# Mask flags branched on ahead of slot 0, and one more 48x512 product behind each first chunk, in a cross-attention kernel on one core

## The chip, the core and the metric

The kernel runs on one core of a Trainium2 chip. The metric is device time in microseconds (us) of one execution, as the median over runs. The profile shows the engines PE (TensorE), DVE (VectorE), ACT (ScalarE), POOL (GpSimd), and SP, the sync engine, which here only issues loads and stores. PEld is PE's weight load, and a q behind an engine's name (SPq, ACTq) marks its issuing of loads.

## What is computed

Eight sequences of 256 rows attend to eight contexts of 1601 rows. There are 32 query heads and 8 key/value heads of width 8, so four query heads share one key/value head:

```python
q = hidden_state @ Wq + bq                    # (8, 256, 256)
k = encoder_hidden_state @ Wk + bk            # (8, 1601, 64)
v = encoder_hidden_state @ Wv + bv
...
scores = jnp.einsum('bkgld,bksd->bkgls', q, k) * scale
scores = scores + encoder_attention_mask[:, :, None, :, :]
attn = jax.nn.softmax(scores, axis=-1)
out = jnp.einsum('bkgls,bksd->bkgld', attn, v)
...
out = out @ Wo + bo
x = out + hidden_state
return (x - mu) * jax.lax.rsqrt(var + EPS) * gamma + beta
```

The mask is an input of 8 x 256 x 1601 floats. In the inputs used here all of it is zero, which the kernel does not know beforehand.

## The kernel before

The work is cut into 32 pairs: a batch times two key/value heads (u = 0 and 1). Q and K are split into three bf16 parts each, laid out as 48 rows, so that one bf16 product of 48 rows gives a score of float32 accuracy; head u stands on partitions 64u to 64u + 47 of `q_op[p]` and `k_op[p]`, p = 0 to 3. A pair needs two passes over its scores. The first, of 32 chunks (2 row tiles, 4 query groups, 4 quarters of the context), finds the maximum of each row: PE writes two products of 401 columns into one of the two PSUM tiles PM, and DVE reduces them into `peaks`. The 32 maxima are reduced to `neg_max` (`reduce_pair`), split into three bf16 parts by POOL (`split_max`), turned by PE (`turn_max`), copied by DVE (`turn_rows`) and loaded by POOL as three more rows into `q_op` (`load_max`). The second pass then has the maximum subtracted inside the product: score tiles of 128 x 512 in the three banks PX, exponentials on ACT into `probs`, products with V into the bank PO.

The order of all engines' work from slot 0 on is written out by hand, one string of letters per pair (`ORDER`: E a score tile with its exponential, M a chunk of the pass over maxima, A and B the halves of the product with V). Slot s does the second pass of pair s and the maxima of the pairs behind it. Ahead of slot 0 the 32 chunks of pair 0 and the first 8 of pair 1 (`FIRST_LEAD`, run.lead) are done by loops of their own.

If any mask value is not zero, PE adds the mask through identity products; if all are zero, these are left out. So PE's program from slot 0 on is there twice, and `flag` says which one runs. Before, the flag is made like this: ACT loads the whole mask in 16 pieces of 128 x 1601 into five places of `probs` (`scan_load`, lines 763 to 767) and sums the absolute values of each (`scan`, line 771); it sums the 16 sums (line 850), POOL adds over the partitions (`raise_flag`, lines 1008 to 1012), and PE reads the result, waits on it and branches (line 722). Since the 40 chunks ahead of slot 0 are done before that is known, they add the mask always, on DVE: `first_chunk` (line 870) is a fused add of PM and `mask_sb` with a running maximum. Its two products belong to one head and two quarters, so both use the same 48 partitions.

SP loads in program order: x and the context of batch 0 (`load_x`), half a mask (`load_mask`; the other half goes through POOL), Q and K rows of pair 0 (`load_first`, with head 1's K rows through ACT, `load_first_k`, line 361), then pairs 1 and 2 (`load_slot`, lines 398 and 406), the inputs of batch 1, the turned mask, pair 3.

The wait ahead of slot 0 on PE, and ACT's scan:

```python
pe.wait_ge(flag_done, 1)
go(pe)
any_mask = pe.value_load(flag[0:1, 0:1].bitcast(I32))
...
for n in range(SCANS):
    scan(n)
    if n + SCAN_RING < SCANS:
        scan_load(n + SCAN_RING)
```

Of the kernel before, what the change touches and what calls it, by code (L numbers as in the profile page):

```python
# [60 lines left out]
SCANS = 16  # L61
SCAN = LT * S * B // SCANS
SCAN_RING = 5
# [8 lines left out]


def first_chunk_of(k):

    return k // 16, k // 4 % 4, k // 2 % 2, k % 2
# [84 lines left out]
class Run:  # L161
# [5 lines left out]
    def __init__(self, px, pm):  # L167
        self.px, self.pm, self.e, self.px_use, self.pm_use, self.named = px, pm, 0, {}, {}, {}
# [8 lines left out]

PROJECTION = [("Q", 0), ("Q", 1), ("KV", 0), ("KV", 1), ("KV", 2), ("KV", 3), ("VT", 0), ("VT", 1)]


def build(nc, xT, xN, ctxT, maskN, maskT, mask_flat, wq, bq, wkv, bkv, wo, bo, gamma, beta, out):
    ctx = ExitStack()
    with ctx:
# [19 lines left out]
        warm = sb("warm", [P, LT])  # L203
# [19 lines left out]
        masked = sb("masked", [P, 2, 2, MB + 1], BF16)  # L223
# [5 lines left out]

        abs_sum = sb("abs_sum", [P, SCANS])  # L230
        abs_copy = sb("abs_copy", [P, SCANS])
        abs_total = sb("abs_total", [P, 1])
        flag = sb("flag", [P, 1])
# [28 lines left out]
        scan_loaded = [sem(f"scan_loaded{t}") for t in range(SCAN_RING)]  # L262
# [18 lines left out]
        flag_done = sem("flag_done")  # L281
# [7 lines left out]
        run = Run(len(PROJECTION), 0)  # L289
        FIRST_LEAD = run.lead  # L290
        run.pm = MCH + FIRST_LEAD
# [65 lines left out]
        def load_first_k(eng, u):  # L357

            for row, _, n in reversed(TERM_GROUPS):
                eng.wait_ge(k_split, 4 + PART_STEP[n - 1])  # L360
                eng.dma_start(k_op[0][TILE * u + row:TILE * u + row + n * HD, :], k_part[64 + u * HD:64 + (u + 1) * HD, 0:n, :])\
                    .then_inc(slot_loaded[0], 16)
# [3 lines left out]
        def _(sp):  # L366
# [23 lines left out]
            def load_slot(b, p):  # L390
                for row, qpart, n in TERM_GROUPS:

                    sp.wait_ge(q_split, 4 * b + PART_STEP[qpart])
                    for u in range(2):
                        src = (2 * p + u) * HD
                        for half in range(2):
# [3 lines left out]
                              .then_inc(slot_loaded[p], 16)  # L400
                for row, _, n in reversed(TERM_GROUPS):

                    sp.wait_ge(k_split, 8 * b + 4 + PART_STEP[n - 1])
                    for u in range(2):
                        src = 64 + (2 * p + u) * HD
                        sp.dma_start(k_op[p][TILE * u + row:TILE * u + row + n * HD, :], k_part[src:src + HD, 0:n, :])\
                          .then_inc(slot_loaded[p], 16)

# [11 lines left out]
            def load_first():  # L420

                sp.wait_ge(pads_ready[0], 1)
                for row, qpart, n in TERM_GROUPS:
                    sp.wait_ge(q_split, PART_STEP[qpart])
                    for u in range(2):
                        for half in range(2):
                            a = (half * KVH + u) * HD
# [712 lines left out]
```

## Time and profile before

| | us |
|---|---|
| median of 3 runs | 1140.19 (1137.87 to 1141.13) |
| the profiled execution | 1141.85 |
| its span, first to last instruction | 1139.8 |
| PE busy | 1084.6 (95%) |
| DVE busy | 993.4 (87%) |
| ACT busy | 971.5 (85%) |
| POOL busy | 259.3 (23%) |
| mean granted clock of PE | 0.962 |

Busy time is given as the profile has it: matmuls are pipelined and their ends are modelled, so a busy PE need not be at its peak. The granted clock is 1.00 at 2.4 GHz and 0.50 at 1.2 GHz. Times within the trace count from the span's start. A row of an engine in order of time gives the start, the duration, engine, source line, operation, output and inputs, and in brackets how long the engine had been idle before it and what released it.

### The profile page before, as it was taken

How to read it: one execution, taken by the hardware profiler on the slowest of the kernel's cores; microseconds unless marked ns; L12 is line 12 of the kernel's file. 1: busy time of each engine (PE TensorE's matmuls, PEld its weight loads, DVE VectorE, ACT ScalarE, POOL GpSimd, SP SyncE). 2: the span in 40 equal slices, each digit the busy share in tenths (PEclk: the TensorE clock that was granted, in tenths of full speed). 3: DMA queues.
4: the chain of work that ended last, by engine and by line, in shares of the span. 5: the costliest groups of instructions: out<-in, count | busy, mean ns of one | idle time of the engine just before them, and what ended most of it. 6: DMA issues, size and time to landing. Idle time of an engine off the chain costs nothing.

```text
span 1139.8 us, 27308 instructions
## 1 busy us (share of the span) xinstructions
PE 1084.6 (95%) x10920; PEld 368.7 (32%) x10920; DVE 993.4 (87%) x1216; ACT 971.5 (85%) x1850; POOL 259.3 (23%) x442
## 2 busy tenths in 40 slices
PE   3869999999999999999999999999999999998995
PEld 1112333333333333333333333333333333332332
DVE  5878999989999999989999999999999899999901
ACT  3547899978998889978998889988999789988894
POOL 3000411135101531035101341025211351012000
PEclk8558999999999999999999999999999999999997
DMA  8960024111521024210331024210241113210000
GB/s 287 348 183 2 9 61 119 49 44 19 153 53 44 17 49 124 52 49 15 109 99 43 15 49 124 52 45 18 56 123 49 45 19 87 52 45 20 3 2 11
DMA packets 50161, 78.16 MB, mean 69 GB/s; under 512 B 8616, under 2 KB 42416, under 8 KB 50032
## 3 DMA queue, kind: packets, MB, share of 16 engines
q1 hardware_dynamic: 43304, 55.08, 18.8%
q10 hardware_dynamic: 3528, 14.32, 3.7%
q0 software_dynamic: 3200, 6.98, 1.8%
q8 instruction: 88, 1.44, 0.5%
q14 instruction: 41, 0.34, 0.1%
HBM read 57.71 MB, written 2.10 MB: 52 GB/s over the span
## 4 chain that ended last, share of the span: by engine, by line
PE 85%; DVE 5%; DMA 4%; issue 4%; ACT 2%; ACTq 0%; POOL 0%; POOLq 0%; DVEq 0%
PE PO L603 37%; PE PX L595 19%; PE PM L540 19%; PE PX L523 4%; DVE peaks L888 4%; DMA probs<-in_mask_flat 3%; PE PX L645 1%; PE PX L512 1%; PE PX L624 1%; ACT probs L807 1%; DMA bkv_sb<-in_bkv 1%; PE PX L534 1%; ACT probs L771 1%; PE PM L577 0%; PE PX L635 0%
## 5 line engine op out<-in xcount | busy, mean ns | idle before, releaser
L888 DVE TENSOR_REDUCE peaks<-PM 128x2 f32<-128x802 f32 x984 | 916.8, 986 | 65.6 <-PE PM L540 58.2
L807 ACT ACTIVATE probs<-PX 128x512 f32<-128x512 f32 (+1 forms) x1664 | 886.3, 595 | 66.3 <-PE PX L595 60.3
L603 PE MATMUL PO<-probs,v_op 128*32 128x256 f32 x6656 | 518.1, 391 | 0.2
L540 PE MATMUL PM<-k_op,q_op 48*128 48x401 bf16 x2048 | 378.4, 346 | 26.5 <-DMA k_op<-k_part 11.1
L595 PE MATMUL PX<-q_op,k_op 51*128 51x512 bf16 (+1 forms) x1664 | 348.3, 386 | 7.9 <-POOL flag L1012 7.6
L603 PEld LDWEIGHTS PO<-probs,v_op 128*32 128x32 f32 x6656 | 139.0, 108 | 223.3 <-issue 156.0
L540 PEld LDWEIGHTS PM<-k_op,q_op 48*128 48x128 bf16 x2048 | 102.5, 94 | 271.4 <-DVE peaks L888 109.1
L595 PEld LDWEIGHTS PX<-q_op,k_op 51*128 51x128 bf16 (+1 forms) x1664 | 115.2, 95 | 192.8 <-ACT probs L807 164.8
L1003 POOL TENSOR_TENSOR att<-oq_sb,recip 128x128 f32<-128x128 f32 x32 | 12.8, 400 | 425.3 <-DVE recip L919 425.3
L973 POOL CAST max_part<-neg_max 128x16 bf16<-128x16 f32 x32 | 6.3, 196 | 263.5 <-DVE neg_max L879 263.5
L991 POOL DMA_DIRECT2D q_op<-max_rows x64 | 38.6, 605 | 66.9 <-DVE max_rows L913 66.9
L523 PE MATMUL PX<-ctxT_sb,wkv_sb 128*128 128x400 f32 (+1 forms) x128 | 50.8, 523 | 1.7 <-DMA bkv_sb<-in_bkv 1.7
L870 DVE CUSTOM_DVE_ANT_1 masked<-PM,mask_sb 128x802 bf16<-128x802 f32 x40 | 38.3, 991 | 7.7 <-issue 5.4
L771 ACT ACTIVATE probs<-probs 128x1601 f32<-128x1601 f32 x16 | 24.6, 1538 | 22.9 <-DMA probs<-in_mask_flat 16.6
L919 DVE RECIPROCAL recip<-oq_sb 128x16 f32<-128x16 f32 x32 | 7.8, 244 | 36.7 <-ACT oq_sb L783 36.7
L742 ACT ACTIVATE vk_f<-PX,bkv_sb 128x400 f32<-128x400 f32 (+1 forms) x32 | 19.0, 594 | 19.9 <-PE PX L523 19.9
L523 PEld LDWEIGHTS PX<-ctxT_sb,wkv_sb 128*128 128x128 f32 x128 | 21.9, 189 | 18.5 <-ACT probs L807 4.8
L308 POOL TENSOR_TENSOR vk_f<-vk_f,k_part 64x800 f32<-64x800 f32 (+1 forms) x14 | 23.9, 1706 | 1.1
L512 PE MATMUL PX<-xT_sb,wq_sb 128*64 128x256 f32 x128 | 18.6, 418 | 5.6 <-DMA bq_sb<-in_bq 5.6
L313 POOL TENSOR_TENSOR k_part<-vk_f,k_part 64x800 bf16<-64x800 f32 (+1 forms) x14 | 22.4, 1603 | 1.1
L996 POOL COPY v_op<-v_all 128x208 f32<-128x208 f32 x33 | 13.1, 400 | 33.2 <-issue 25.7
L787 ACT ACTIVATE y_sb<-PX 128x512 f32<-128x512 f32 x7 | 4.2, 597 | 16.5 <-PE PX L645 16.5
(72 smaller groups left out, 333.9 us busy)
## 6 DMA issues: line engine op xcount, KB each, us to landing
probs<-in_mask_flat ACTq DMA_DIRECT2D x16, 800.5 KB, 11.9
ctxT_sb<-in_ctxT SPq DMA_DIRECT2D x24, 400.0 KB, 5.9
maskT_sb<-in_maskT SPq DMA_DIRECT2D x8, 896.0 KB, 6.8
mask_sb<-in_maskN POOLq DMA_DIRECT2D x8, 800.5 KB, 6.5
mask_sb<-in_maskN SPq DMA_DIRECT2D x8, 800.5 KB, 4.5
maskT_sb<-in_maskT SPq DMA_DIRECT2D x8, 640.0 KB
k_op<-k_part SPq DMA_DIRECT2D x63, 75.0 KB
ctxT_sb<-in_ctxT SPq DMA_DIRECT2D x8, 401.0 KB, 8.2
```

Of the source, the lines that this page charges most:

```text
L308: ops.tensor_tensor(src, src, part[:, 0, :], ALU.subtract).then_inc(step, 1)
L313: ops.tensor_tensor(part[:, 2, :], src, part[:, 1, :], ALU.subtract).then_inc(step, 1)
L512: last = nc.tensor.matmul(bank[half * KVH * HD:(half + 1) * KVH * HD, 0:L], lhsT=wq_sb[:, kt, 2 * half + k, :], rhs=xT_sb[:, kt, :], start ...
L523: last = nc.tensor.matmul(bank[:, 0:n], lhsT=wkv_sb[:, kt, :], rhs=ctxT_sb[:, kt, c * MB:c * MB + n], start=kt == 0, stop=kt == KT - 1)
L540: return nc.tensor.matmul(out, lhsT=q_op[p][TILE * u:TILE * u + PAD, col:col + P], rhs=k_op[p][TILE * u:TILE * u + PAD, s0:s0 + MB + 1], s ...
L595: nc.tensor.matmul(bank[0:n, :], lhsT=k_op[p][TILE * u:TILE * u + ROWS, st * P:st * P + n], rhs=q_op[p][TILE * u:TILE * u + ROWS, half * H ...
L603: last = nc.tensor.matmul(PO[32 * j:32 * j + VW, 0:L], lhsT=v_op[p][0:n, st, j % 2, w:w + VW], rhs=probs[0:n, ring, j, a:a + L], start=st ...
L771: nc.scalar.activation(scan_place(n), scan_place(n), ACT.Abs, accum_out=abs_sum[:, n:n + 1])\
L807: nc.scalar.activation(probs[0:n, (ST * p + st) % PRING, half * 2 + u, :], PX[use % 3][0:n, :], ACT.Exp).then_inc(px_taken, 1)
L870: nc.vector.tensor_tensor_reduce(out=masked[:, mod], in0=PM[mod][:, :, 0:MB + 1], in1=twice, scale=1.0, scalar=LOWEST, op0=ALU.add, op1=AL ...
L888: nc.vector.tensor_reduce(peaks[:, pair % 2, :, g, lt, c], PM[mod][:, :, 0:MB + 1], axis=AX.X, op=ALU.max)\
L991: pool.dma_start(q_op[p][TILE * u + PAD:TILE * u + ROWS, :], max_rows[u * n:(u + 1) * n, :])\
```

## The change

There are now two flags. The first tells of batch 0 alone: ACT sums the two halves of `mask_sb`, which are loaded for the kernel anyway (`scan_half`), PE multiplies the two sums by a column of ones (`sum_over_partitions`), ACT sums the result into `flag[0]` (`take_flag`), and PE branches on it before the first chunk. The second takes in the other seven batches in 14 pieces (`load_piece`, `scan_piece`, a ring of five places of its own, `pieces`), and PE branches on it behind the sixth chunk of pair 1, two chunks ahead of slot 0. The sum over POOL and the 16-piece scan are gone.

Since the first chunks now know their mask, they no longer add it on DVE: `first_chunk` on PE takes the two heads of one quarter, on partitions 0 to 47 and 64 to 111, and DVE reduces them with a plain maximum. The chunks run through the first half of the context first, so that the first 16 need K's first half alone. Behind each of the 32 chunks of pair 0 PE does one more product of 48 rows and 512 columns into PO, which nothing reads (`keep_clock`). Q's rows of head 1 go through POOL, K's rows in two halves, and SP issues ten of the pieces between the loads of pair 1. The output weights are loaded late, by SP instead of ACT, and DVE fills `k_op[2]` and `k_op[3]` before the splits instead of behind them.

```diff
-PROJECTION = [("Q", 0), ("Q", 1), ("KV", 0), ("KV", 1), ("KV", 2), ("KV", 3), ("VT", 0), ("VT", 1)]
+PROJECTION = [("Q", 0), ("Q", 1), ("KV", 0), ("KV", 1), ("KV", 2), ("KV", 3), ("FLAG", 0), ("VT", 0), ("VT", 1)]
...
+        def load_piece(eng, i):
+            if i >= PIECE_RING:
+
+                eng.wait_ge(abs_done, LT + i - PIECE_RING + 1)
+            b, t = 1 + i // LT, i % LT
+            eng.dma_start(pieces[:, i % PIECE_RING, :], maskN[b, t * P:(t + 1) * P, :])\
+                .then_inc(piece_loaded[i % PIECE_RING], 16)
...
+            def first_chunk(k, with_mask):
+
+                lt, g, c = first_chunk_of(k)
+                w = MB + c // 2
+                if k in (0, MCH // 2):
+                    pe.wait_ge(first_k_loaded[c // 2], 6 * 16)
+                if k == 0:
+                    pe.wait_ge(first_q_loaded, 6 * 16)
+                    pe.wait_ge(first_q_pool_loaded, 6 * 16)
...
+                for u in range(2):
+                    last = peak_product(PM[k % 2][:, u, 0:w], 0, u, lt, g, c, start=not with_mask, w=w)
+                last.then_inc(pm_ready, 1)
+
+            def sum_over_partitions(n, bank, use):
+
+                px_free(use)
+                pe.wait_ge(abs_done, n)
+                pe.wait_ge(ones_ready, 1)
+                nc.tensor.matmul(bank[0:1, 0:n], lhsT=ones[:], rhs=abs_sum[:, 0:n], start=True, stop=True)\
+                    .then_inc(px_ready, 1)
...
+            def keep_clock(k):
+
+                nc.tensor.matmul(PO[:], lhsT=q_op[0][0:PAD, 0:P], rhs=q_op[0][0:PAD, 0:HALF], start=True, stop=True)
+
+            def lead_chunk(k, with_mask):
+                use, flag_use = MCH + k, len(PROJECTION)
+                if k == LEAD_FLAG:
+                    sum_over_partitions(LT + PIECES, PX[flag_use % 3], flag_use)
+                if k == FIRST_TURN:
+                    turn_max(0, use % 2, use)
+                peak_chunk(0, 1, k, use % 2, use, with_mask)
...
-            pe.wait_ge(flag_done, 1)
+
+            pe.wait_ge(px_taken, PROJECTION.index(("FLAG", 0)) + 1)
             go(pe)
-            any_mask = pe.value_load(flag[0:1, 0:1].bitcast(I32))
+            first_mask = pe.value_load(flag[0:1, 0:1].bitcast(I32))
+            with pe.If(first_mask == 0):
+                first_part(False)
...
+            pe.wait_ge(px_taken, len(PROJECTION) + 1)
+            go(pe)
+            any_mask = pe.value_load(flag[0:1, 1:2].bitcast(I32))
...
                 if kind == "Q":
                     take_q(0, k, PX[n % 3], n)
+                    if k == 1:
+                        scan_half(1)
                 elif kind == "KV":
                     take_kv(k, PX[n % 3], n)
-                    if k % 2:
-                        scan_load(k // 2)
+                    if k == 3:
+                        scan_half(0)
+                        load_piece(act, 2)
+                        load_piece(act, 3)
+                    elif k > 0:
+                        load_piece(act, k - 1)
+                elif kind == "FLAG":
+                    take_flag(LT, 0, PX[n % 3], n)
```

On PE, where the projections end and the chunks of pair 0 begin, the program had this; a name behind "waits" is the semaphore, and `slot_loaded0` stands for all Q and K rows of pair 0:

```order
L534 MATMUL PX<-ident_f,vk_f 128x64 [waits px_taken]
L534 MATMUL PX<-ident_f,vk_f 128x64 x4
L534 MATMUL PX<-ident_f,vk_f 65x64
L540 MATMUL PM<-k_op,q_op 128x401 [waits slot_loaded0]
L540 MATMUL PM<-k_op,q_op 128x401 x3
```

and now has this at the same place:

```order
L638 MATMUL PX<-abs_sum,ones 1x2 [waits ones_ready,abs_done,px_taken]
L574 MATMUL PX<-ident_f,vk_f 128x64 [waits consts_ready,px_taken]
...
L574 MATMUL PX<-ident_f,vk_f 65x64
L800 TENSOR_LOAD flag [waits px_taken]
L801 COMPARE_AND_BRANCH
L580 MATMUL PM<-k_op,q_op 128x400 [waits first_q_pool_loaded,first_q_loaded,first_k_loaded0]
L580 MATMUL PM<-k_op,q_op 128x400
L744 MATMUL PO<-q_op 128x512
```

A sum, a read of the flag and a branch stand ahead of the first chunk, which waits for half of K, and one more product follows each chunk.

On PE in the chunks of pair 1, the turn of pair 0's maxima (`max_part`) stood like this, and the branch behind the last of the eight chunks:

```order
L577 MATMUL PM<-ident_b,max_part 48x128 [waits pm_taken,max_split]
L540 MATMUL PM<-k_op,q_op 128x401 [waits pm_taken]
...
L722 TENSOR_LOAD flag [waits flag_done]
L723 COMPARE_AND_BRANCH
L595 MATMUL PX<-q_op,k_op 128x512 [waits max_loaded0,px_taken]
```

and now the sum of the second flag stands ahead of the turn:

```order
L580 MATMUL PM<-k_op,q_op 128x401 [waits pm_taken]
L580 MATMUL PM<-k_op,q_op 128x401
L638 MATMUL PX<-abs_sum,ones 1x16 [waits ones_ready,abs_done,px_taken]
L607 MATMUL PM<-ident_b,max_part 48x128 [waits pm_taken,max_split]
L580 MATMUL PM<-k_op,q_op 128x401 [waits pm_taken]
```

The turn, and with it the load of the maxima, is now queued behind a wait for all 16 sums.

On SP, the loads of pair 0's K rows and pair 1's rows stood like this (`pads_ready` is DVE's fill of `k_op`):

```order
L361 DMA k_op<-k_part 8x1601 [waits k_split]
L361 DMA k_op<-k_part 16x1x1601 [waits k_split]
L361 DMA k_op<-k_part 24x1x1601 [waits k_split]
L398 DMA q_op<-q_part 24x1x512 [waits q_split,pads_ready1]
L398 DMA q_op<-q_part 24x1x512 x3
L398 DMA q_op<-q_part 16x1x512 [waits q_split]
L398 DMA q_op<-q_part 16x1x512 x3
```

and now like this, from the last K rows of pair 0 on:

```order
L385 DMA k_op<-k_part 24x1x801 [waits k_split]
L368 DMA pieces<-in_maskN 128x1601
L422 DMA q_op<-q_part 24x1x512 [waits q_split,pads_ready1]
L422 DMA q_op<-q_part 24x1x512 x3
L368 DMA pieces<-in_maskN 128x1601 [waits abs_done] x2
L422 DMA q_op<-q_part 16x1x512 [waits q_split]
L422 DMA q_op<-q_part 16x1x512 x3
L368 DMA pieces<-in_maskN 128x1601 [waits abs_done]
```

The pieces of the mask stand between the loads of pair 1, and wait for ACT's scan of an earlier piece.

## Rows read from the trace of the kernel before

**Rows 1.** Stretches: us; busy PE, PEld, DVE, ACT, POOL; granted clock; DMA share; GB/s.

```profile
20.00:30.00 10.00, 0.77 (x3) 0.40 (x4) 4.00 (x4) 4.49 (x5) 1.77 (x3) 0.50 0.81 259
...
30.00:70.00 40.00, 32.88 (x80) 5.03 (x78) 37.49 (x79) 21.90 (x30) 2.08 (x6) 0.50 1.00 332
...
77.84:93.92 16.08, 15.92 (x88) 3.63 (x90) 11.41 (x12) 10.43 (x20) 0.18 (x1) 0.50 0.13 21
...
200.00:600.00 400.00, 398.17 (x4171) 137.59 (x4168) 371.38 (x441) 361.22 (x694) 102.27 (x170) 1.00 0.24 62
```

**Rows 2.** PE in order of time: start, us, what, [idle before, releaser].

```profile
29.23 1.52 PE L540 MATMUL PM<-k_op,q_op 48*128 48x401 bf16 x4 [11.13 <-DMA k_op<-k_part]
31.27 1.76 PE L540 MATMUL PM<-k_op,q_op 48*128 48x401 bf16 x4 [0.52 <-DVE peaks L870]
...
77.84 0.58 PE L595 MATMUL PX<-q_op,k_op 51*128 51x512 bf16 x1 [7.57 <-POOL flag L1012]
...
85.48 0.52 PE L540 MATMUL PM<-k_op,q_op 48*128 48x401 bf16 x2
85.79 0.63 PE L595 MATMUL PX<-q_op,k_op 51*128 51x512 bf16 x2
86.36 1.08 PE L603 MATMUL PO<-probs,v_op 128*32 128x256 f32 x8
```

**Rows 3.** DVE in order of time, up to slot 0 and into it.

```profile
16.74 0.99 DVE L313 TENSOR_TENSOR k_part<-vk_f,k_part 64x800 bf16<-64x800 f32 x1
...
30.21 0.99 DVE L870 CUSTOM_DVE_ANT_1 masked<-PM,mask_sb 128x802 bf16<-128x802 f32 x1 [5.42 <-issue]
...
62.89 0.22 DVE L879 TENSOR_REDUCE neg_max<-peaks 128x16 f32<-128x64 f32 x1
...
66.19 0.22 DVE L913 COPY max_rows<-PM 48x128 bf16<-48x128 bf16 x1
...
78.80 6.53 DVE L888 TENSOR_REDUCE peaks<-PM 128x2 f32<-128x802 f32 x7 [7.39 <-PE PM L540]
...
93.92 9.18 DVE L888 TENSOR_REDUCE peaks<-PM 128x2 f32<-128x802 f32 x10 [0.46 <-PE PM L540]
```

**Rows 4.** SP's issues in order of time: start, us spent issuing, what, count.

```profile
3.38 0.48 SPq L375 DMA_DIRECT2D mask_sb<-in_maskN  x1
12.17 8.68 SPq L428 DMA_DIRECT2D q_op<-q_part  x12
20.89 2.46 SPq L361 DMA_DIRECT2D k_op<-k_part  x3
```

**Rows 5.** ACT in order of time: the last K eviction, issues, scans.

```profile
16.42 0.60 ACT L742 ACTIVATE vk_f<-PX,bkv_sb 128x401 f32<-128x401 f32 x1 [0.75 <-PE PX L523]
...
22.01 2.64 ACTq L767 DMA_DIRECT2D probs<-in_mask_flat  x3
24.69 1.54 ACT L771 ACTIVATE probs<-probs 128x1601 f32<-128x1601 f32 x1 [5.95 <-issue]
...
66.14 1.54 ACT L771 ACTIVATE probs<-probs 128x1601 f32<-128x1601 f32 x1 [0.66 <-DMA probs<-in_mask_flat]
```

**Rows 6.** POOL in order of time: V copies, load of the maxima, flag.

```profile
18.88 2.89 POOL L996 COPY v_op<-v_all 128x208 f32<-128x208 f32 x4 [7.53 <-ACT v_all L756]
...
66.72 1.27 POOL L991 DMA_DIRECT2D q_op<-max_rows  x2 [2.35 <-DVE max_rows L913]
76.50 0.40 POOL L1012 PARTITION_ALL_REDUCE flag<-abs_total  x1 [8.51 <-issue]
```

**Rows 7.** By line: mask halves' landing; V copies (ns min/median/max); maxima loads' landing.

```profile
DMA to landing us min/median/max: 8.3/10.6/12.9
...
L996 POOL COPY v_op<-v_all x33: 347/350/1117, 18.9 to 1044.8; 128x208 f32<-128x208 f32 x33
...
DMA to landing us min/median/max: 1.8/2.2/5.5
```

More of the change, by code:

```diff
@@ L388, in load_maskT, with load_slot_q @@
                 sp.dma_start(maskT_sb[0:REST, ST - 1, :], maskT[b, (ST - 1) * P:S, :]).then_inc(maskT_loaded[1], 16)
-            def load_slot(b, p):
-                for row, qpart, n in TERM_GROUPS:
+            def load_slot_q(b, p, groups=TERM_GROUPS):
+                for row, qpart, n in groups:
                     sp.wait_ge(q_split, 4 * b + PART_STEP[qpart])
@@ L418, in load_res @@
                 sp.dma_start(xN_sb[:], xN[b].rearrange("(t p) d -> p t d", p=P)).then_inc(res_loaded, 16)
[L420 to L427, printed above, removed]
-                            sp.dma_start(q_op[0][TILE * u + row:TILE * u + row + n * HD, half * HALF:(half + 1) * HALF],
-                                         q_part[a:a + HD, qpart:qpart + 1, :].to_broadcast([HD, n, HALF]))\
-                              .then_inc(slot_loaded[0], 16)
-                load_first_k(sp, 0)
@@ L440, in _ @@
+            load_piece(sp, 6)
+            load_slot_q(0, 1, TERM_GROUPS[1:2])
+            load_piece(sp, 7)
+            load_slot_q(0, 1, TERM_GROUPS[2:])
+            load_piece(sp, 8)
+            load_slot_k(0, 1)
+            for i in range(9, PIECES):
+                load_piece(sp, i)
+            sp.wait_ge(pads_ready[2], 1)
+            load_slot(0, 2)
             load_x(1)
+            sp.wait_ge(max_loaded[0], 32)
             load_maskT(0, 0)
             load_maskT(0, 1)
+            sp.wait_ge(pads_ready[3], 1)
@@ L444, in slot @@
+            load_slot(0, 3)
+            for dst, src in ((wo_sb, wo), (bo_sb, bo), (gamma_sb, gamma), (beta_sb, beta)):
+                sp.dma_start(dst[:], src).then_inc(out_weights_loaded, 16)
+            sp.wait_ge(first_q_loaded, 6 * 16)
+            sp.wait_ge(first_q_pool_loaded, 6 * 16)
+            for h in range(2):
+                sp.wait_ge(first_k_loaded[h], 6 * 16)
+            sp.sem_inc(slot_loaded[0], LOADS)
             def slot(s):
                 b, p = s.b, s.p
-                if p == 0 and not s.follows:
-                    sp.wait_ge(pads_ready[3], 1)
-                    load_slot(0, 3)
@@ L936, in _ @@
             nc.vector.memset(peaks[:], LOWEST).then_inc(peaks_ready, 1)
+            nc.vector.memset(ones[:], 1.0).then_inc(ones_ready, 1)
+            for p in range(2, PAIRS):
+                pads(p)
             dve.wait_ge(peaks_ready, 1)
```

193 lines of the change are left out of this document (101 added, 92 removed).

## The prediction, made before the changed kernel was run

> **What bounds the kernel now.** I read the trace by stretches first, then each engine in order of time, then the issue queues. Over the long middle TensorE (PE) is busy 398.17 of 400 us at a granted clock of 1.00 [rows 1]: the 32 slots are PE work, and no row of that part is touched by the change. What the change touches is the stretch ahead of slot 0, which begins at 77.84 us with the first score product, after PE had stood idle 7.57 us for the flag [rows 2]. That stretch has three parts. Up to 29.23 PE waits for the K rows of pair 0 (11.13 us idle) [rows 2]. From 30.21 to 62.89 VectorE (DVE) takes the 32 chunks of pair 0 with its fused add-and-maximum: 32.68 us, 1.02 us each [rows 3]. From the pair's reduction at 62.89 to 77.84 are 14.95 us: eight chunks of pair 1, and then the flag, whose partition sum on POOL starts only at 76.50, after 8.51 us in which nothing else ran there [rows 6]. In all of it the clock stands at 0.50, and it stays there through the first 16.08 us of slot 0, to 93.92 [rows 1]. Since everything behind slot 0's first product is unchanged, the end moves by as much as that product does, plus what the clock does there.
>
> The profiled execution took 1141.85 us (span 1139.8, 2.05 around it), 1.66 more than the median of the runs, 1140.19. I sum against the former and move the difference to the latter. About 0.3% (3.4 us) is what a measurement of this kernel can tell from no change.
>
> **Start of the first chunk.** Before, all rows of K for pair 0 had to land. Now chunk 0 needs the first half only, with Q's rows divided between the sync queue (SP) and POOL. SP issued twelve Q loads in 8.68 us from 12.17, 0.72 each; six end at 16.5. It issued three K loads in 2.46 us, 0.82 each; six end at 21.4 [rows 4]. Their data is not what holds them: the first half's parts are done at 16.74 + 0.99 = 17.73 [rows 3]. From the end of the last K issue before (20.89 + 2.46 = 23.35) to the product at 29.23 are 5.9 us; the nearest lower row is the median landing of the 64 small POOL loads, 2.2 [rows 7]. So the first product stands between 23.6 and 27.3; mask pieces crowd both cases, and I take the middle, 25.4. DVE began 0.98 after PE, when four products ran in line; a pair on two row groups starts its follower after 0.31 (85.48 to 85.79) [rows 2], so I take 0.7: DVE begins at 26.1 instead of 30.21. **Gain 4.1, from 2.2 to 5.9.**
>
> The first flag must not end later than that. Its own wait is mask half 0, issued at 3.38 and landed 12.9 later, 16.3 [rows 4, 7]; ScalarE's (ACT) last K eviction ends at 17.02, a scan is about 1.7, so 18.7. Two piece issues stand before the eviction of the sum; three took 2.64 [rows 5], so 1.8 at most: 20.5, 0.4 for the eviction, and 0.94 from flag to product as before (76.90 to 77.84) [rows 2, 6]: about 21.9. Hidden behind the K rows by 1.7 or more; without that cover it would set the start. The scan ahead of K chunk 0 delays that eviction under 1 us and is made up by the next but one. The POOL flag sum and its 8.51 us go; moved output weights are not needed before slot 4. These cost nothing.
>
> **Pace of pair 0.** The plain maximum runs at 9.18 us for ten (0.915 from start to start) at the full clock and 6.53 for seven (0.92) at the half [rows 3]. PE at the half clock needs 0.31 for a pair and, for the 512 columns, between 0.40 (0.31 scaled from 401 columns) and 0.63 (85.79) [rows 2]: 0.71 to 0.94 per chunk, so DVE sets the pace either way, or misses it by 0.03. 32 × 0.915 = 29.3 instead of 32.68. **Gain 3.4, from 2.6 (0.94 each) to 3.4.** The reduction falls at 55.4.
>
> **From the reduction to slot 0.** Two things end here. The maxima of pair 0 must be turned, copied and loaded: before, the copy came 3.30 us after the reduction (66.19) and POOL's issue at 66.72 [rows 3, 6]. Now the copy is 3.0 behind (three chunks of 0.915 and the turn), POOL's first issue 0.5 later, its second 0.64 after that, and a landing is 1.8, 2.2 or 5.5 (least, median, most) [rows 7]: 6.3 to 9.6 behind the reduction. Before, all of it hid behind the flag. The eight chunks and the branch need less: six reductions and 0.94, about 6.4. I take 8.5, nearer the late end, because SP streams the next batch's inputs just then. **14.95 becomes 8.5: gain 6.4, from 5.3 to 8.6.** What is late next is thus the load of the maxima, not a flag.
>
> That holds if the second flag's scan is over when PE comes to its sum, a turn ahead of the copy at 58.4, about 57.4. The scan of 14 pieces starts near 24 as before (24.69 [rows 5]). Bytes: 14 × 0.82 MB (128 rows of 1601 floats) and about 1 MB of slot loads are 12.5 MB; at the 332 GB/s of 30 to 70 us [rows 1] from 16.3 that is 53.9, and 1.7 for the last scan: 55.6. Hidden by 1.8 us.
>
> **The clock.** The extra product makes PE busier between 26 and 55, but DVE paces that part, and eight chunks without it follow. Slot 0 then starts at the half clock as before, and pays the same 16.08 us; no gain, ±1 for when the clock rises.
>
> **Sum.** 4.1 + 3.4 + 6.4 = 13.9: slot 0 at 63.9, the profile at 1127.9, the median at **1126.3 us**; by its bounds alone 1122.3 to 1130.1.
>
> **Rivals.** *The clock is up when slot 0 starts.* In the 16.08 us DVE did 12 reductions [rows 1]; at the full clock 12 × 0.915 = 11.0, 5.1 less: 1121.2. Against it: from 30 to 70 PE was busy 32.88 of 40 us and the clock stayed at 0.50 [rows 1]; with the pair side by side, it is busy 0.71 to 0.94 of 0.92 now, not surely more; and between 20 and 30, with PE busy 0.77 of 10, the clock was at the half [rows 1], which is what eight chunks without the extra product resemble. The Trainium skill, "TensorE: Matmul & The Clock Gate", Part 1, says that the throttled state is the default and that sustained activity releases it. By that rule the first stage before should have risen too, and its row does not agree. Chance 0.10.
>
> *The second flag is late.* The old scan paced 16 pieces in 43.1 us (24.69 to 67.8 [rows 5]), 2.69 each. Fourteen at that pace from 24 end at 61.7, 4.3 behind the sum's place; turn, copy and load queue behind it on PE: 1130.6. For it: pieces now share SP's queue with eighteen loads of pair 1. Against: the old queue carried 16 pieces, two pairs' loads and the next inputs. Chance 0.12.
>
> *POOL's Q rows are late.* POOL's four copies at 18.88, beside DVE's splits, took 2.89 us [rows 6], the longest of them 1.117 against a median of 0.350 [rows 7]. Six issues of 0.64 made 3.2 times as long are 12.3: from 12.2 to 24.5, and 5.5 to land, 30.0; chunk 0 is then 4.6 later: 1130.9. At the mean slowing of those copies, 2.1 times, it hides: 12.2 + 8.0 + 5.5 = 25.7. The Trainium skill, "SBUF — State Buffer", section "SBUF: two separate sides", says that loads issued by POOL starve while certain VectorE operations hold a port which both use. That rule speaks against this edit; the copies agree in kind, no row here shows an issue of a load held. Chance 0.08.
>
> *The extra product sets the pace: slower than before.* If the two products of a chunk do not run side by side at the half clock, each is 0.44 (31.27: four in 1.76 [rows 2]), and with 0.57 for the third (85.79 to 86.36 [rows 2]) a chunk is 1.45: 32 × 1.45 = 46.4, 17.1 over the forecast: 1143.4. It turns to slower than before from 1.35 us a chunk. Against it: the same two products start the next 0.31 later in slot 0. Chance 0.04, which also stands for a change that does not do what it says.
>
> **How the numbers follow.** Forecast 0.66, the rivals 0.10, 0.12, 0.08, 0.04. The range 1120.5 to 1131.5 takes in the forecast's bounds, the clock and both late loads. Faster by over 0.3% (under 1136.8) is all but the last, less a little for two late things at once: 0.93; within 0.3% 0.03; slower 0.04.
>
> **What the trace would show.** First product near 25.4, waiting for a DMA and not for the flag; reductions 0.92 apart; the sum product not waiting for ACT; PE idle before slot 0's first score for the load of the maxima, near 63.9; clock at half there and up some 16 us later. Wrong would be: a first product after 27.3, reductions over 0.95 apart, an idle PE at the second sum, or a full clock at slot 0.

## Result and the profile after

The changed kernel takes 1133.1 us in the median (1131.54 to 1133.63, four runs) against 1139.49 of the kernel before (1137.87 to 1141.13, four runs): a ratio of 0.9944, interval 0.9929 to 0.996. It is 6.4 us faster where 13.9 were forecast. The profiled execution took 1133.63 us with a span of 1131.7, so the two profiles differ by 8.1 us of span.

PE in order of time, in the profile after (start, us, what, [idle before, releaser]), answers to [rows 2]:

```profile
28.55 0.51 PE L580 MATMUL PM<-k_op,q_op 48*128 48x400 bf16 x2 [6.66 <-DMA k_op<-k_part]
28.86 0.63 PE L744 MATMUL PO<-q_op 48*128 48x512 bf16 x1
...
60.00 0.21 PE L638 MATMUL PX<-abs_sum,ones 128*1 128x16 f32 x2
60.54 0.27 PE L607 MATMUL PM<-ident_b,max_part 128*48 128x128 bf16 x1 [0.33 <-DVE peaks L966]
60.75 1.12 PE L580 MATMUL PM<-k_op,q_op 48*128 48x401 bf16 x4
62.48 0.52 PE L580 MATMUL PM<-k_op,q_op 48*128 48x401 bf16 x2 [0.61 <-DVE peaks L966]
67.00 0.85 PE L580 MATMUL PM<-k_op,q_op 48*128 48x401 bf16 x4 [4.00 <-issue]
67.64 0.63 PE L654 MATMUL PX<-q_op,k_op 51*128 51x512 bf16 x1
```

The first product still waits for K rows, at 28.55 instead of 29.23. The sum for the second flag (L638, 60.00) waits for nobody: the scans are over. But behind the sixth lead chunk (the lead chunks are those of pair 1) PE stands idle 4.00 us for no engine and no transfer that the profile names ("issue"), and the first score of slot 0 (L654) comes at 67.64 instead of 77.84.

DVE in order of time answers to [rows 3]:

```profile
18.67 0.99 DVE L316 TENSOR_TENSOR k_part<-vk_f,k_part 64x800 bf16<-64x800 f32 x1
...
29.11 28.86 DVE L951 TENSOR_REDUCE peaks<-PM 128x2 f32<-128x800 f32 x32 [5.96 <-PE PM L580]
58.00 0.22 DVE L957 TENSOR_REDUCE neg_max<-peaks 128x16 f32<-128x64 f32 x1
...
61.31 0.22 DVE L991 COPY max_rows<-PM 48x128 bf16<-48x128 bf16 x1
...
95.66 0.22 DVE L957 TENSOR_REDUCE neg_max<-peaks 128x16 f32<-128x64 f32 x1
```

The 32 chunks run without a gap, 28.86 / 32 = 0.90 us each. ACT, POOL and the issue queues (ACTq, SPq) answer to [rows 4 to 6]; first ACT, which issues the first four mask pieces (before, it issued all 16):

```profile
15.67 0.34 ACTq L368 DMA_DIRECT2D pieces<-in_maskN  x1
17.01 0.33 ACTq L368 DMA_DIRECT2D pieces<-in_maskN  x1
18.35 0.60 ACT L828 ACTIVATE vk_f<-PX,bkv_sb 128x401 f32<-128x401 f32 x1 [0.75 <-PE PX L563]
18.36 0.82 ACTq L368 DMA_DIRECT2D pieces<-in_maskN  x2
```

Then SP and POOL, each in order of time:

```profile
16.96 6.90 SPq L385 DMA_DIRECT2D k_op<-k_part  x9
...
66.17 0.37 SPq L406 DMA_DIRECT2D maskT_sb<-in_maskT  x1
```

```profile
13.02 3.43 POOL L376 DMA_DIRECT2D q_op<-q_part  x6 [1.58 <-DVE q_f L311]
...
61.82 1.26 POOL L1071 DMA_DIRECT2D q_op<-max_rows  x2 [2.33 <-DVE max_rows L991]
```

All four pieces of 0.82 MB are issued by 19.18, ahead of the last issue for K's first half (the sixth of the nine, 20.91 to 21.59). POOL issues the maxima at 61.82 to 63.08; SP waits for their landing before it issues the transposed mask at 66.17, so they landed about 3 us behind the second issue. By stretches (columns as in [rows 1]):

```profile
30.00:58.00 28.00, 27.63 (x93) 3.96 (x92) 27.97 (x32) 17.29 (x22) 0.00 (x0) 0.50 0.86 302
58.00:67.64 9.64, 3.58 (x18) 1.01 (x18) 6.02 (x9) 0.27 (x2) 2.10 (x6) 0.50 0.68 207
67.64:82.78 15.14, 14.65 (x78) 2.81 (x75) 12.22 (x13) 9.48 (x19) 0.00 (x0) 0.50 0.49 134
82.78:95.66 12.88, 12.29 (x136) 3.65 (x134) 12.10 (x14) 10.50 (x20) 0.00 (x0) 1.00 0.21 60
```

With the extra product PE is busy 27.63 of 28 us ahead of the reduction, and the clock stands at 0.50 all the same. It rises 15.14 us into slot 0, where it took 16.08 before.

The account of the two profiles, in the forecast's terms: DVE's first chunk 30.21 to 29.11, gain 1.1; the 32 chunks 32.68 to 28.89 (58.00 - 29.11), gain 3.8; reduction to slot 0 14.95 to 9.64, gain 5.3. Together 10.2. Behind slot 0's start 2.1 of that are lost: slot 0's start to the end is 1061.96 us before and 1064.1 after. 1.3 of these lie in the tail, from the turn of the last result to the end (15.5 us before, 16.8 after). 0.8 of the 1.3 come with the clock, which falls earlier against the end: at 1128.16 before, inside the last projection, and at 1117.02 after, ahead of it. Of before and then of after:

```profile
1127.50 3.11 PE L645 MATMUL PX<-wo_sb,attT 128*128 128x256 f32 x8 [0.78 <-ACT attT L787]
```

```profile
1118.26 3.75 PE L704 MATMUL PX<-wo_sb,attT 128*128 128x256 f32 x8 [0.78 <-ACT attT L873]
```

The other 0.5 of the tail lie between the issue of the last store and the end (3.98 us before, 4.46 after). 0.3 of the 2.1 are in slot 0 up to the next reduction (28.02 us, 27.75 before), and for the 0.5 between there and the tail no cause is shown. The difference between 8.1 and 6.4 is that the profiled execution before (1141.85) stood 2.4 above the median of its runs here, and the one after 0.5.

### The profile page after: what moved, and what is told of

Same layout as the page of the kernel before. It is cut to its first block, busy times and chain, and to the rows that moved or that the text cites. A ratio compares the mean times of both kernels' runs of the same rounds, so it can differ in the third digit from the quotient of the medians.

```text
span 1131.7 us, 27312 instructions
## 1 busy us (share of the span) xinstructions
PE 1086.9 (96%) x10956; PEld 369.7 (33%) x10956; DVE 991.4 (88%) x1177; ACT 971.5 (86%) x1852; POOL 261.2 (23%) x446
## 4 chain that ended last, share of the span: by engine, by line
PE 86%; DVE 8%; issue 3%; DMA 1%; ACT 1%; ACTq 0%; POOL 0%; POOLq 0%; DVEq 0%; SPq 0%
PE PO L662 38%; PE PX L654 20%; PE PM L580 19%; PE PX L563 4%; DVE peaks L966 4%; DVE peaks L951 3%; PE PX L704 2%; PE PX L552 1%; PE PX L683 1%; ACT probs L893 1%; DMA bkv_sb<-in_bkv 1%; DMA k_op<-k_part 1%; PE PX L574 1%; PE PM L607 0%; PE PX L694 0%
## 5 line engine op out<-in xcount | busy, mean ns | idle before, releaser
L580 PE MATMUL PM<-k_op,q_op 48*128 48x401 bf16 (+1 forms) x2048 | 364.7, 346 | 21.6 <-DVE peaks L966 9.8
L654 PE MATMUL PX<-q_op,k_op 51*128 51x512 bf16 (+1 forms) x1664 | 348.6, 386 | 0.3
L654 PEld LDWEIGHTS PX<-q_op,k_op 51*128 51x128 bf16 (+1 forms) x1664 | 115.1, 95 | 185.3 <-ACT probs L893 165.4
L951 DVE TENSOR_REDUCE peaks<-PM 128x2 f32<-128x800 f32 (+1 forms) x32 | 28.9, 984 | 6.0 <-PE PM L580 6.0
L852 ACT ACTIVATE pieces<-pieces 128x1601 f32<-128x1601 f32 x14 | 21.5, 1534 | 10.9 <-DMA pieces<-in_maskN 8.6
L744 PE MATMUL PO<-q_op 48*128 48x512 bf16 x32 | 20.1, 629 | 0.0
L1076 POOL COPY v_op<-v_all 128x208 f32<-128x208 f32 x33 | 11.9, 365 | 31.9 <-issue 25.7
```

The costliest lines, as they stand in the source:

```text
L580: return nc.tensor.matmul(out, lhsT=q_op[p][TILE * u:TILE * u + PAD, col:col + P], rhs=k_op[p][TILE * u:TILE * u + PAD, s0:s0 + w], start= ...
L654: nc.tensor.matmul(bank[0:n, :], lhsT=k_op[p][TILE * u:TILE * u + ROWS, st * P:st * P + n], rhs=q_op[p][TILE * u:TILE * u + ROWS, half * H ...
L951: nc.vector.tensor_reduce(peaks[:, 0, :, g, lt, c], PM[k % 2][:, :, 0:MB + c // 2], axis=AX.X, op=ALU.max)\
```

## Experiments

Three questions were open: what the 4.00 us at the second branch are, what holds the first K rows, and whether the extra product or the clock has a part in it. Each kernel was timed against the kernel before in the same rounds. The theory at the start: the jump over the unused copy of the first part costs the 4 us, the mask pieces hold the K rows, the extra product does nothing.

**One copy of the first part.**

```diff
             with pe.If(first_mask == 0):
                 first_part(False)
-            with pe.Else():
-                first_part(True)
```

> The changed kernel with only one copy of the first part: the Else of the first branch, the first part with the mask added, is left out, so nothing is jumped over between the sixth lead chunk and the second branch. Left out is the case of a first mask half that is not zero. In the changed kernel PE stands idle 4.00 us there (62.48 + 0.52 to 67.00) although the second flag is taken at 60.51 + 0.18. Theory A (the jump over 32 chunks of unused code costs the time, since the code behind it has to be fetched): the seventh lead chunk comes under 1 us behind the sixth, about 63.5; the first score then waits for the load of the maxima, which landed at about 66.2 (when SP issues the transposed mask, 66.17), so slot 0 begins near 66.4 instead of 67.64 and the kernel gains about 1.2 us: 1131.9 us. Theory B (the load of the flag into a register and the branch itself cost it): 4 us remain, slot 0 at 67.6, 1133.1 us.

Measured 1130.91 us, ratio 0.9927 (0.9909 to 0.9946). PE at the same place:

```profile
63.11 0.52 PE L580 MATMUL PM<-k_op,q_op 48*128 48x401 bf16 x2 [0.61 <-DVE peaks L964]
64.01 0.52 PE L580 MATMUL PM<-k_op,q_op 48*128 48x401 bf16 x2 [0.38 <-DVE peaks L964]
...
66.10 0.58 PE L654 MATMUL PX<-q_op,k_op 51*128 51x512 bf16 x1 [0.67 <-DMA q_op<-max_rows]
```

The 4.00 us are gone: the seventh lead chunk follows 0.90 behind the sixth, flag load and branch included, and what ends last is now the load of the maxima. The reduction fell at 58.64 here, so slot 0 starts 7.46 behind it instead of 9.64. What goes on in the gap is seen in the queues that fetch instructions. In the changed kernel, from 62.5 to 67.1 us (queue, packets, MB, share):

```profile
q1 hardware_dynamic: 356, 0.52, 31.4%
q8 instruction: 2, 0.03, 2.6%
...
```

With one copy, from 62 to 67:

```profile
q1 hardware_dynamic: 526, 0.78, 42.5%
...
q14 instruction: 1, 0.01, 1.0%
```

Two blocks of instructions (0.03 MB) are fetched on q8, one inside the gap and one as PE goes on (up to 66.9 us there is one alone), and none without the jump. The Trainium skill, "Runtime: NRT & Kernel Launch", section "Instruction fetch mechanics", says that prefetch is sequential and that a taken branch to a target outside of what is held forces a fetch before execution goes on; these rows agree. By the idle times the jump costs 3.6 us (4.00 against 0.38). A block's own transfer takes about 1 us of that (2.6% of 16 engines' 4.6 us for the two); what the rest goes into no row shows, and no run has a shorter jump.

**The next batch's inputs behind the maxima.** SP's five issues for batch 1, which stood ahead of the wait for the maxima, go behind the transposed mask; alone, and with one copy.

```diff
-            load_x(1)
             sp.wait_ge(max_loaded[0], 32)
             load_maskT(0, 0)
             load_maskT(0, 1)
+            load_x(1)
```

> The changed kernel with the next batch's inputs (five issues of SP at 56.35 to 59.42, 1.9 MB) put behind the wait for the maxima and the transposed mask. Theory A (two things end ahead of slot 0, the jump and the load of the maxima, which is crowded by these inputs): the maxima land 2.2 us or less behind their second issue at 63.08, so by 65.3 instead of 66.2, but the seventh lead chunk stays at 67.0 and slot 0 at 67.6: 1133.1 us, no change. Theory B (PE waits for the maxima in some form): slot 0 comes 1 us earlier, 1132.1 us.

> Both edits of the two runs before: one copy of the first part (the case of a first mask half that is not zero is left out), and the next batch's inputs behind the maxima. Theory A: neither the jump nor the crowded load is left, slot 0's first score waits for the load of the maxima alone, at about 65.2, 2.4 us earlier than in the changed kernel: 1130.7 us. Theory B (branch itself): slot 0 stays at 67.0 to 67.6 and the time at 1133 us.

Measured 1130.93 us alone (0.9926, 0.991 to 0.9943) and 1129.29 with one copy (0.9914, 0.9888 to 0.994). Alone, PE still stands at the branch:

```profile
62.78 0.52 PE L580 MATMUL PM<-k_op,q_op 48*128 48x401 bf16 x2 [0.61 <-DVE peaks L966]
66.86 0.85 PE L580 MATMUL PM<-k_op,q_op 48*128 48x401 bf16 x4 [3.56 <-issue]
```

Slot 0 starts at 67.50, 9.19 behind the reduction at 58.31. Against the changed kernel's 9.64, and 10.04 in its repeat below, that is 0.45 and 0.85 us at this place. The median is 2.2 us below the changed kernel's and 0.8 below its repeat's, and the intervals of the ratios overlap, so no gain beyond this place is shown. With one copy as well, slot 0 comes 6.58 behind the reduction: the maxima land in time, 0.9 us better than with one copy alone. So two things stood ahead of slot 0, as the theory had it: the jump ended last, and behind it a load crowded by 1.9 MB of inputs.

**No extra product.**

```diff
                 for k in range(MCH):
                     first_chunk(k, with_mask)
-                    keep_clock(k)
```

> The changed kernel without the extra 48x512 product behind each first chunk. Theory A (DVE sets the pace of the first chunks, and the product does nothing for the clock, which stood at 0.50 from 21.34 to 82.78 with it): reductions stay 0.90 to 0.92 us apart, the clock stands at the half up to some 15 us into slot 0, and the time stays at 1133.1 us within 1 us. Theory B (the product sets the pace, 0.31 for a pair and 0.59 for itself being 0.90): the chunks come closer than 0.90 and the kernel gains up to 32 x 0.03 = 1 us. Theory C (the product keeps the clock from something worse, so that PE falls behind DVE without it): the first part or slot 0 gets longer by over 1 us.

Measured 1132.66 us (0.9946, 0.9929 to 0.9963). DVE:

```profile
28.40 28.86 DVE L950 TENSOR_REDUCE peaks<-PM 128x2 f32<-128x800 f32 x32 [7.15 <-PE PM L580]
```

The 32 chunks take the same 28.86 us. Theory A: the product costs nothing and gives nothing.

**Mask pieces behind the K rows.** Pieces 0 to 3 are issued by ACT after its three K loads.

```diff
                     if k == 3:
                         scan_half(0)
-                        load_piece(act, 2)
-                        load_piece(act, 3)
-                    elif k > 0:
-                        load_piece(act, k - 1)
...
             load_first_k(act, 1, (1,))
+            for i in range(4):
+                load_piece(act, i)
```

> The changed kernel with mask pieces 0 to 3 (0.82 MB each, issued by ACT from 15.67 to 19.2) issued behind ACT's three K loads instead, from about 25. Theory A (the K rows of the first half, whose parts were done at 19.66 and whose last issue ended by about 21.4, land only at 28.4 because 3.3 MB of pieces stand in the way): the first product comes 2 to 4 us behind the last issue, at 23.5 to 25.5 instead of 28.55. The scan of the pieces then ends at about 59 instead of 55.87, and PE waits for it at the second sum, so that slot 0 stays at about 67 and the time at 1133 us within 1.5. Theory B (the issues or the small packets hold the K rows, not the pieces): the first product stays at 28 to 29.

Measured 1136.19 us (0.9979, 0.9962 to 0.9995), slower than the changed kernel. PE, then ACT's last scan:

```profile
23.09 0.52 PE L580 MATMUL PM<-k_op,q_op 48*128 48x400 bf16 x2 [1.31 <-DMA k_op<-k_part]
...
63.76 0.21 PE L638 MATMUL PX<-abs_sum,ones 128*1 128x16 f32 x2 [9.15 <-issue]
```

```profile
62.03 1.54 ACT L852 ACTIVATE pieces<-pieces 128x1601 f32<-128x1601 f32 x1 [0.75 <-DMA pieces<-in_maskN]
```

The first product comes 5.5 us earlier, though the parts of K were done only 0.4 sooner (19.29 against 19.66). So the pieces held the K rows. But the last piece is now scanned at 62.03 instead of 54.25, the second sum waits 9.15 us for it, and slot 0 starts at 71.43. The expectation had the first product a little late (23.5 to 25.5) and the price at the second flag too low by 3.8 us (67.64 to 71.43 at slot 0).

**Larger extra products.** Two of 128 rows by 128 columns, 512 wide, behind each first chunk; then the same behind the lead chunks too, with one copy and the inputs late.

```diff
-                nc.tensor.matmul(PO[:], lhsT=q_op[0][0:PAD, 0:P], rhs=q_op[0][0:PAD, 0:HALF], start=True, stop=True)
+                for _ in range(2):
+                    nc.tensor.matmul(PO[:], lhsT=ident_b[:], rhs=k_op[0][:, 0:HALF], start=True, stop=True)
```

> The changed kernel with the extra 48x512 product behind each first chunk replaced by two of 128 rows by 128 columns, 512 wide, still into the idle bank. At the half clock a chunk then takes PE 0.31 + 2 x 0.43 to 0.63 = 1.2 to 1.5 us, more than DVE's 0.915. Theory A (the clock stays down because the first chunks leave most of the array idle, 48 rows being used by each product): the clock rises within the first chunks, DVE sets the pace again, the reduction falls within 1.5 us of 58.0, and the clock falls back in the idle 4 us at the second branch, so slot 0 pays as before: 1133 us within 1.5. Theory B (the clock does not follow what PE does here): it stays at 0.50, chunks are 1.2 to 1.5 us apart, the reduction falls 9 to 18 us later and the kernel is slower than before, 1142 to 1151 us.

> As the run with one copy of the first part and the next batch's inputs behind the maxima (the case of a first mask half that is not zero is left out), and two 128x512 products behind each first chunk and each of the eight lead chunks. Theory A: the clock is up in the first chunks and is still up at slot 0, which then does not pay its 10 to 16 us at the half clock: the second pair's reduction follows slot 0's start by about 22.5 us instead of 25.7, and the kernel takes 1129.3 - 3.5 = 1126 us, up to 5 less. Theory B (PE's gap ahead of slot 0 is enough to lower it again): as without the products, 1129 to 1131 us.

Measured 1133.51 us (0.9949, 0.9936 to 0.9962) and 1130.66 (0.9924, 0.9894 to 0.9954). By stretches, the first of the two, and then the other from slot 0's start:

```profile
30.68:34.35 3.67, 3.67 (x11) 0.71 (x12) 2.26 (x3) 2.15 (x4) 0.00 (x0) 0.50 1.03 326
34.35:61.27 26.92, 25.88 (x120) 6.23 (x118) 26.89 (x31) 16.30 (x20) 0.00 (x0) 1.00 0.84 286
61.27:65.08 3.81, 1.65 (x11) 0.57 (x11) 3.54 (x6) 0.27 (x2) 0.94 (x5) 1.00 0.96 303
65.08:71.15 6.07, 1.16 (x7) 0.39 (x7) 2.38 (x4) 0.00 (x0) 1.15 (x2) 0.50 0.40 138
71.15:82.14 10.99, 10.49 (x52) 2.11 (x51) 9.40 (x11) 7.29 (x14) 0.00 (x0) 0.50 0.53 165
```

```profile
67.48:71.64 4.16, 3.66 (x20) 1.23 (x19) 4.16 (x6) 3.73 (x8) 0.00 (x0) 1.00 0.86 280
71.64:78.46 6.82, 6.39 (x41) 1.28 (x41) 5.23 (x7) 4.19 (x9) 0.00 (x0) 0.50 1.05 362
```

The clock does rise with the larger products, 3.67 us into the chunks, at a price: first product to reduction is 30.6 us instead of 29.45. In the first run it falls at 65.08, among the lead chunks, which have no such product there, and ahead of the gap at the branch (66.14 to 70.50), so it was not the gap that brought it down, as theory A had said. In the second, where the lead chunks have them too, it is up when slot 0 starts, and falls 4.16 us later all the same. Theory A of the second run falls: the second pair's reduction comes 25.57 behind slot 0's start, 25.71 without the products. No run has two products of 48 rows behind a chunk, so whether their rows or their number raised the clock is not shown.

**The second branch inside the first.** Every case is kept; the way without a mask has no code to jump over. With the inputs late.

```diff
             with pe.If(first_mask == 0):
                 first_part(False)
+                pe.wait_ge(px_taken, len(PROJECTION) + 1)
+                go(pe)
+                any_mask = pe.value_load(flag[0:1, 1:2].bitcast(I32))
+                with pe.If(any_mask == 0):
+                    second_part(False)
+                with pe.Else():
+                    second_part(True)
             with pe.Else():
                 first_part(True)
+                pe.wait_ge(px_taken, len(PROJECTION) + 1)
+                second_part(True)
```

> The changed kernel with the next batch's inputs behind the maxima, and the second branch put inside the first one's case of a zero mask, so that no code is jumped over on that way, and every case is kept (the slots stand there three times). Theory A (only the jump over unused code costs): as with one copy left out, slot 0 6.5 to 7.5 us behind the reduction, 1129.3 us. Theory B (the length of the code, or a branch inside a branch, costs as much): 9 to 10 us behind the reduction, 1131 to 1133 us.

Measured 1128.73 us (0.9906, 0.9876 to 0.9937).

```profile
63.89 0.52 PE L580 MATMUL PM<-k_op,q_op 48*128 48x401 bf16 x2 [0.38 <-DMA q_op<-max_rows]
64.20 0.63 PE L654 MATMUL PX<-q_op,k_op 51*128 51x512 bf16 x1
```

The reduction fell at 57.62, slot 0 6.58 behind it, as with the copy left out. A branch inside a branch and a third copy of the slots cost nothing that shows.

**Filling PE's idle time with single products.** On the run before: 14 products while PE waits for K, one behind each first chunk and lead chunk, and one behind each chunk of slot 0's opening.

```diff
             def first_part(with_mask):
+                pe.wait_ge(ones_ready, 2)
+                for k in range(14):
+                    keep_clock(k)
...
-                nc.tensor.matmul(PO[:], lhsT=q_op[0][0:PAD, 0:P], rhs=q_op[0][0:PAD, 0:HALF], start=True, stop=True)
+                nc.tensor.matmul(PO[:], lhsT=ident_b[:], rhs=filler[:], start=True, stop=True)
```

> As the run with the nested branch, and PE never left with little to do before slot 0 is under way: 14 products of 128 rows by 512 columns on a constant tile while it waits for the first K rows, one behind each first chunk and lead chunk in place of the 48-row one, and one behind each chunk of slot 0 up to the first product with the values. Theory A (the clock fell in slot 0's opening because PE has little to do there, 71.64 in the run before with the larger products, and rose late in the first chunks because they leave the array mostly idle): the clock is up before the first chunk or within it, and stays up through slot 0; the second pair's reduction follows slot 0's first score by 22 to 23.5 us instead of 26.8, the first chunks stay 0.90 to 0.92 us apart, and the kernel takes about 1125.5 us, 3 less than nested alone. Theory B (a clock that is up early is lowered again in slot 0 whatever PE does): 1128.7 us or more.

Measured 1133.72 us (0.9957, 0.9942 to 0.9972), 5 us worse than without.

```profile
22.99:29.82 6.83, 3.52 (x17) 1.06 (x14) 1.80 (x2) 5.80 (x8) 0.00 (x0) 1.00 1.02 326
29.82:59.22 29.40, 28.30 (x88) 6.27 (x90) 29.37 (x32) 16.30 (x20) 0.00 (x0) 0.50 0.78 271
```

The clock rose early, but PE ran out of products 3.06 us before K came (first product 27.64), it fell at 29.82, and one product a chunk did not raise it again: it stood at the half to 81.02. There PE set the pace, 0.99 us a chunk against 0.90: first product to reduction is 31.6 us, 2.1 more, and slot 0 up to the next reduction 29.0 instead of the nested version's 26.8. Theory B has the time's side but not its reason: nothing was lowered in slot 0, since nothing was up.

**Two pieces late.** On the nested version, pieces 2 and 3 behind ACT's K loads, 0 and 1 left where they are.

```diff
                         scan_half(0)
-                        load_piece(act, 2)
-                        load_piece(act, 3)
...
             load_first_k(act, 1, (1,))
+            for i in range(2, 4):
+                load_piece(act, i)
```

> As the run with the nested branch, with mask pieces 2 and 3 issued behind ACT's K loads (at about 23) and pieces 0 and 1 left where they are. Theory A (the K rows and the second flag draw on the same DMA time: with all four pieces late the first product came 5.5 us earlier and the second sum 3.8 us later): the first product comes about 2.5 us earlier, near 25.7; the scans end about 3 us later, near 57.5, just where the sum wants them (reduction near 55.2 + 1.9); slot 0 comes 1 to 2.5 us earlier and the kernel takes 1126.5 to 1128 us. Theory B (each us that the K rows gain is lost at the second flag in full): 1128.7 us within 0.7.

Measured 1125.27 us (0.9878, 0.986 to 0.9895).

```profile
24.55 0.51 PE L580 MATMUL PM<-k_op,q_op 48*128 48x400 bf16 x2 [2.63 <-DMA k_op<-k_part]
...
57.90 0.21 PE L638 MATMUL PX<-abs_sum,ones 128*1 128x16 f32 x2 [1.84 <-issue]
...
62.12 0.63 PE L654 MATMUL PX<-q_op,k_op 51*128 51x512 bf16 x1
```

The first product comes 3.6 us before the nested version's 28.17, although the parts of K were done 1.9 later (19.74 against 17.83); the sum for the second flag waits 1.84 us for the last scan, and slot 0 starts 2.1 earlier. The K rows and the second flag draw on the same DMA time (share 0.96 from the first product to the reduction), and by slot 0's start a division between "all four first" and "all four last" is better than all four first. By the time alone this is not shown, since the ratios' intervals overlap; the time is below the 1126.5 that was the forecast's lower edge.

**The changed kernel again.**

> The changed kernel once more, unchanged, on the same chip and in the same rounds, for the spread of one profile against another: first product within 1 us of 28.55, slot 0 9.2 to 9.7 us behind the reduction, the clock's rise 9 to 16 us behind slot 0's first score, the time 1133 us within 0.7.

Measured 1131.75 us (0.9936, 0.9921 to 0.995); first product 29.08, slot 0 at 68.56, 10.04 behind the reduction, the clock up 13.2 later. The gap is 0.3 us past its forecast, the time 0.55 below: differences of under 1.5 us between kernels are read from places in the trace here, not from times.

**Holding the clock through slot 0's opening.** On the version with two pieces late: two 128x512 products behind each first and lead chunk, and one behind each chunk of slot 0 up to the first product with the values.

```diff
+            def keep_clock(k, n=2):
+                for _ in range(n):
+                    nc.tensor.matmul(PO[:], lhsT=ident_b[:], rhs=k_op[0][:, 0:HALF], start=True, stop=True)
...
                         peak_chunk(pair // PAIRS, pair % PAIRS, k, mod, use, with_mask)
+                        if s.pair == 0 and not any(o[0] == "PVA" for o in s.steps[:s.steps.index((kind, arg, use))]):
+                            keep_clock(k, 1)
```

> As the run with pieces 2 and 3 late and the nested branch, and in place of the 48-row product two of 128 rows by 512 columns behind each first chunk and lead chunk (these raised the clock 3.7 to 4.5 us after the first chunk in two runs, where one of them did not), and one behind each chunk of slot 0 up to the first product with the values. Theory A (with the clock up at slot 0's start, something for PE to do in its opening keeps it up): the clock stays at full from about 30 us on, the second pair's reduction follows slot 0's first score by 22 to 24 us instead of 25.9; the first chunks pay 1.1 to 1.5 us for the time before the rise, so the kernel takes 1123 to 1124.5 us. Theory B (it falls again in slot 0 all the same, or the products cost PE there what the clock gives): 25 us or more from score to reduction, and 1126 to 1127 us.

Measured 1123.67 us (0.9871, 0.9854 to 0.9887).

```profile
22.77:29.48 6.71, 6.71 (x20) 1.18 (x20) 4.46 (x5) 4.08 (x5) 0.00 (x0) 0.50 0.89 320
29.48:54.49 25.01, 24.45 (x114) 5.91 (x112) 24.88 (x29) 17.59 (x23) 0.00 (x0) 1.00 0.91 343
54.49:61.47 6.98, 6.30 (x32) 1.64 (x31) 6.70 (x10) 0.97 (x4) 2.10 (x6) 1.00 0.24 40
61.47:85.24 23.77, 23.01 (x218) 7.04 (x217) 23.04 (x26) 19.91 (x38) 0.00 (x0) 1.00 0.64 200
```

The clock is up from 29.48 on and stays up. The second reduction comes 23.77 us behind slot 0's start, 25.88 with two pieces late alone; the first chunks pay 2.3 us for it (31.7 from first product to reduction against 29.45), of which the second sum gives 1.1 back, since its scan is no longer late. Its first product came 1.8 us before that of two pieces late alone, but so were the parts of K done (17.54 against 19.74), ahead of anything that this edit touches. The intervals of the last two versions overlap; that the clock holds is shown, that it is worth 1.6 us is not. Either is faster than both kernels of the case.

## Why the prediction missed

**Start of the first chunk: the first step that failed, and the larger.** The forecast had the first product at 25.4 (23.6 to 27.3): SP's last issue for K's first half at 21.4, and a landing between 2.2 us, a median of [rows 7], and the 5.9 of the kernel before, on the ground that "mask pieces crowd both cases". The issue ended as forecast, at 21.59. The term that was mis-sized is the landing: the first product came 6.96 behind the issue, at 28.55, and the gain was 1.1 instead of 4.1. Here 3.3 MB of pieces went out from 15.67 to 19.2, right ahead of the last K rows. Counted the same way, the first product comes 6.5 to 7.2 us behind that issue in all ten traces with four pieces ahead, 2.9 and 2.1 in the two with two ahead, and 1.9 with none: the 2.2 was right for K rows that nothing crowds. Before, three of the first five pieces were issued at 22.01, behind ACT's K loads [rows 5]. The crowding was not the same in both cases, and the change itself made it. The parts of K were also done 1.9 later (19.66 against 17.73), but this hardly counts: in the run without the extra product they were done at 17.77, and the first product still came at 27.85.

**The first flag** was hidden, as forecast: taken at about 21, 7 us ahead of the first product.

**Pace.** Right: 0.90 us a chunk, a gain of 3.8 against 3.4. DVE paces it, with or without the extra product.

**Reduction to slot 0: the second step that failed.** 9.64 instead of 8.5. The load of the maxima was named as what is late next, and the turn, copy and issue came about where they were put (copy 3.31 behind the reduction, landing 8.2 behind). But it was not what ended last: PE came out of the second branch at 67.00, 0.8 behind the landing. That branch was priced at the 0.94 of the old one. It stands behind a jump over the other copy of the first part, which the old one did not, and PE stood idle there for 4.00. Without the jump and with the load uncrowded this stretch is 6.58 us, near the 6.3 that was its lower bound.

**The second flag** was hidden: the last scan was done at 55.87 (forecast 55.6), the sum at 60.00 did not wait. That it had 4.1 us to spare is partly luck: the first chunk was late. With an earlier first product and late pieces the sum waited, 1.84 and 9.15 us.

**The clock** stood at the half at slot 0's start, as forecast; the rival of a full clock did not come true, and its price was too high: with products that held it at full, slot 0 up to the next reduction is 2.1 to 4.3 us shorter (23.77 against 25.88 with two pieces late and 28.02 in the changed kernel), not 5.1. The Trainium skill, "TensorE: Matmul & The Clock Gate", Part 1, was weighed against it, that sustained activity releases the throttle; 27.63 of 28 us busy at 0.50 do not agree with that rule as put, where the larger products at 6.71 of 6.71 do.

**POOL's Q rows** were not late: six issues in 3.43 us, 0.57 each, from 13.02. The starving that the Trainium skill, "SBUF — State Buffer", section "SBUF: two separate sides", warns of does not show in these issues. But little of DVE's work lay beside them: its last two operations on Q, from 13.06 to 14.21, while its splits of K began at 16.36, so this is a weak test of the rule. (The rival's milder case, 25.7, would not quite have hidden behind the forecast's 25.4 either.)

**Sum.** "Everything behind slot 0's first product is unchanged" held to 2.1 us only. Start 3.0 short, reduction 1.1 short, pace 0.4 over: 3.7, which puts slot 0 at 67.64 instead of 63.9. 2.1 more were lost behind it, 1.3 of them in the tail. The remaining 1 us between the 1126.3 that was forecast and the 1133.1 that was measured is the place of the two profiled executions above their medians: 1.66 was taken off for it, and the one after stood 0.5 above. The true time lies 1.6 us above the range.

## What to carry to other kernels

A landing time is a property of what is queued beside the load, so a price from a quiet stretch does not hold for one that the change fills. Where a stretch stands under a branch in two forms, the jump from the end of the first over the second can cost time, as it did here: put what follows into the branch, so that the common way runs through. And where two waits end nearly together, undo both before judging one.

## What was not expected of the hardware

Where PE jumped over the unused copy of the first part (32 first chunks and six lead chunks), it stood idle for 3.56 to 4.39 us in all six traces that have the jump, and for no more than 0.38 at that place in the seven that do not. In the changed kernel a block on the instruction queue is fetched in the gap. A PE that was busy 27.63 of 28 us with 48-row products did not get the full clock; with two 128-row products a chunk it did, 3.67, 4.54 and 6.71 us into the chunks in three runs. And a full clock at slot 0's start was lost 4.16 us later, in an opening in which PE was busy 3.66 of these.
